# One kernel for a whole four-layer block: the Silu table load moved forward, one step's decays moved behind the experts, masks in front of scans

## The chip, the cores and the metric

The kernel runs on one core of one Trainium2 chip. The metric is the device time of one execution in microseconds (us). Before the change it was 776.55 us, the median of three runs (776.54 to 776.77). Engines are named as in the profile: PE is the tensor engine, PEld its weight loads, DVE the vector engine, ACT the scalar engine, POOL GpSimd, SP the engine that issues the DMAs.

## What is computed

x is [2048, 128]. Four layers follow one another, each adding the layernorm of its result to x:

```
x = x + ln(attention(ln(x)))      # 16 heads of 64, higher-order linear attention, running state
x = x + ln(moe(ln(x)))            # silu(x@w1.T)*(x@w3.T)@w2.T: 8 routed experts (top 2) + 2 shared, hidden 256
x = x + ln(ssm(ln(x)))            # h = h*exp(delta*A) + (delta*x)*B ; y = sum_n h*C ; 16 states per channel
x = x + ln(ffn(ln(x)))            # 2 experts of 8 chosen for the whole sequence, gelu, width 512
```

In the third layer delta = softplus(x @ W_delta), and B and C are x @ W_B and x @ W_C. The state h is carried along all 2048 tokens, one first-order recurrence for each channel and each of the 16 states.

## The kernel before

**Tiles, groups, slots.** The 2048 tokens are 16 tiles of 128 (T tiles), and 8 groups of two tiles. The main loop has 17 slots, s = 0 to 16. Slot s does the attention of tile s and the back half of tile s-1 (`attention_slot`, written once for each engine: L774 for PE, L1246 for ACT, L1682 for DVE). The MoE of group g (`expert_group`) runs behind the odd slots 3, 5, ..., 15 (`EXPERTS_AFTER`, g = 0 to 6), and for g = 7 behind slot 16. The slot after it, an even one, "prepares" the group for the third layer (`PREPARE_IN`): its result is normalised, B, C and delta are made. From slot 5 on each slot also takes four scan steps of the third layer (`STEPS`); slot 16 takes two, and two more follow. A group has eight scan steps (`NH`), each with two of the 16 states, so an odd slot has the steps n = 0 to 3 of a group and an even slot n = 4 to 7. The last two groups (steps 48 to 63) run behind the last experts.

**Who sets the order.** Nothing is scheduled at run time: each engine has one list of instructions in order, and semaphores join them. PE writes into a ring of five PSUM banks (`JOBS`, `bank_of`): a job takes bank (its place in the list) mod 5, and waits until the job five places before it was drained. So `k1` waits for the mask of `b0`, `wt0` and `wt1` for those of `b1` and `b2`, `v0` for that of `b3`, `v1` for the copy of `k0` on ACT, `kt0` for that of `k1`. In a preparing slot PE's list between `wt1` and `v0` also holds the transposes of `x_scan` (`scan_transposes`, L1034), which ACT writes in `group_normed` behind the copy of `k1`.

**One scan step j.** ACT writes two decays, exp(A*delta), into one of two PSUM banks (`decay_step`, L1192). POOL multiplies dx by the spread B (`drive_step`, L628). DVE runs two scans (`scan_step`, L1541). POOL multiplies the result by C (`weighted`) and adds it up (`y_add`, `y_fold`). ACT's `behind_scan(j)` waits for both scans of step j, writes the decays of step j+2 and saves the last state. On ACT `behind(0)` stands between the copies of `q1` and `k0`, `behind(1)` behind that of `v1`, `behind(2)` behind that of `kt1`, and `behind(3)` behind the copy of the attention result (`y_copy`, L1260). B and C come by DMA as 512 KB broadcasts into a ring of three (`spread`).

**DVE's order in a slot**: the state sum; the statistics of a row tile (`row_start`); in a preparing slot `group_sum`; scan step 0; in a preparing slot `group_end` (it writes `m_bias`, L1610, for `x_scan`); the four masks `b0` to `b3` (L1690); `row_sum`; scan steps 1 and 2; `row_end` (c_bias, L1530); the second state sum; the four masks `a0` to `a3`; scan step 3.

**The start of the experts.** ACT copies the group's input (`expert_input`), does `y_copy` and `behind(3)`, loads the Silu table (L1327) and takes the first Silu. PE's first hidden products (L1024 to L1026) need only the input copies and drained banks; those of the second expert wait for `hid`, the product on DVE (L1670) of the first expert's Silu with its gate. Behind the group ACT loads the table with exp and ln again (L1334).

Of the kernel before, what the change touches and what calls it, by code (L numbers as in the profile page):

```python
# [5 lines left out]
P = 128  # L6
D = 128
T = 2048
NT = T // P

W = 512
# [5 lines left out]
NG = NT // GT  # L17
# [6 lines left out]
NH = NS // 2  # L24
LAG = 3
RS = 4
# [107 lines left out]
def sandwich(nc, a, out, bc_dram):  # L134
    with ExitStack() as ctx:
        def sb(name, shape, dt=F32):
            return ctx.enter_context(nc.sbuf_tensor(name, shape, dt))
# [25 lines left out]
        y_sb = sb("y_sb", [P, 2, D])  # L163
        a_stats, a_mv, a_var, a_rstd = sb("a_stats", [P, 6]), sb("a_mv", [P, 2]), sb("a_var", [P, 1]), sb("a_rstd", [P, 1])
        c_stats, c_mv, c_var = sb("c_stats", [P, 6]), sb("c_mv", [P, 2]), sb("c_var", [P, 1])
        c_rstd, c_bias = sb("c_rstd", [P, 1]), sb("c_bias", [P, 1])


        r_stats = sb("r_stats", [P, IT, 6])
# [48 lines left out]
        delta2, dx2 = sb("delta", [P, 2, G]), sb("dx", [P, 2, G])  # L218
        soft = sb("soft", [P, G])
        y_sum = sb("y_sum", [P, W])  # L220
        drive2, hs2, hc2 = [sb(n, [P, 2, W]) for n in ("drive", "hs", "hc")]


        Wr = sb("Wr", [P, E1])
# [70 lines left out]
            return drive2[:, j % 2, :] if j < EARLY else drive_late[:, j % RS, :]  # L295

        def hs_of(j):
            return hs2[:, j % 2, :] if j < EARLY else hs_late[:, j % RS, :]

        def hc_of(j):  # L300
            return hc2[:, j % 2, :] if j < EARLY else hc_late[:, j % RS, :]

        def reuse(j):

            depth = 2 if j < EARLY else RS
            return j - depth if j - depth >= (0 if j < EARLY else EARLY) else None

        def delta_of(g):
# [265 lines left out]
        def _(pool):  # L574
# [26 lines left out]

            def next_row_rstd(t):
                pool.wait_ge(c_var_ready, t + 1)
                pool.tensor_tensor(c_rstd[:], c_var[:], neg_half[:, 0:1], ALU.pow).then_inc(c_rstd_ready, 1)

            def result_rstd(n):
                k = slice(0, GT if n < NG else IT)
# [46 lines left out]
            def y_add(j):  # L654
                g, n = j // NH, j % NH
                pool.wait_ge(hc_done, j + 1)
                if n > 1:
                    pool.wait_ge(y_added, NH * g + n - 1)
                pool.tensor_tensor(y_sum[:], y_sum[:], hc_of(j), ALU.add).then_inc(y_added, 1)  # L659

            def y_fold(g):

                pool.wait_ge(y_added, NH * g + NH - 1)
                pool.tensor_tensor(group_T(g), y_sum[:, 0:G], y_sum[:, G:2 * G], ALU.add).then_inc(y_added, 1)

            def scan_step(j):

                n = j % NH
                weighted(j)
                if n >= 2:  # L670
                    y_add(j - 1)
                if n == NH - 1:
                    y_add(j)
                    y_fold(j // NH)

            def gate_power(g):
                pool.wait_ge(gate_dif, g + 1)
# [3 lines left out]
            for s in range(1, NT + 1):  # L681
                t = s - 2
                g = PREPARE_IN.get(s)
                if g is not None:
                    result_rstd(g)
                if t >= 0:
                    row_rstd(t)
                if g is not None:
                    next_rstd(g)
                steps = STEPS.get(s, [])  # L690
                for i, j in enumerate(steps):
                    if (j + 1) % NH and j + 1 < EARLY:
                        drive_step(j + 1)
                    scan_step(j)
                    if i == 1:
                        next_row_rstd(t)
                    if i == min(2, len(steps) - 1) and s < NT - 1:
                        tile_lower(s + 1)
                if not steps and t >= 0:
                    next_row_rstd(t)  # L700
                if not steps and s < NT - 1:
                    tile_lower(s + 1)
                for i in SPLIT_IN.get(s, ()):
                    lower_part(i)
                if g is not None:
                    delta_x(g)
                    if g * NH < EARLY:
                        drive_step(g * NH)
                if s in EXPERTS_AFTER:
                    gate_power(EXPERTS_AFTER[s])  # L710
            row_rstd(NT - 1)
            for i, j in enumerate(STEPS[NT + 1]):
                if j + 1 < EARLY:
                    drive_step(j + 1)
                scan_step(j)
                if i == 0:
                    next_row_rstd(NT - 1)
            gate_power(NG - 1)
            result_rstd(NG - 1)
            next_rstd(NG - 1)  # L720
            for j in range(EARLY, NSTEP):
# [459 lines left out]
        def _(act):  # L1181
# [28 lines left out]
            def row_normed(t):  # L1210
                act.wait_ge(c_bias_ready, t + 1)
                if t == 0:
                    act.wait_ge(xT_filled, NI)
                if t >= XN:
                    act.wait_ge(moeT_filled, (t - XN) // GT + 1)
                act.activation(xn[:, t % XN, :], x[:, t, :], ACT.Identity, scale=c_rstd[:, 0:1],
                               bias=c_bias[:, 0:1]).then_inc(xn_row_ready, 1)

            def group_normed(g):
                act.wait_ge(m_bias_ready, g + 1)  # L1220
# [25 lines left out]
            def attention_slot(s):  # L1246
# [9 lines left out]
                def behind(i):  # L1256
                    if i < len(steps):
                        behind_scan(steps[i])
# [54 lines left out]
                    expert_input(EXPERTS_AFTER[s])  # L1313
                if not first:
                    y_copy()
                behind(3)
                if prepared is not None:
                    decay_step(NH * prepared)
                    decay_step(NH * prepared + 1)
# [1 line left out]
            def expert_input(g):  # L1321
                act.wait_ge(moeT_filled, g + 1)
                act.activation(xg_hi, bank[MISC][:, 0:G], ACT.Copy).then_inc(xg_hi_ready, 1)
                act.activation(group_T(g), bank[MISC][:, 0:G], ACT.Copy).then_inc(moeT_ready, 1)

            def expert_group(g):
                act.preload_act_table(ACT.Silu)  # L1327
                for i in range(NE):
                    for m in range(2):
                        act.wait_ge(ab_filled, 2 * NE * g + 2 * i + m + 1)  # L1330
                        if i:
                            act.wait_ge(hid_ready, 2 * NE * g + 2 * i + m - 1)
                        act.activation(sil[:, m, :], bank[2 * m][:, 0:G], ACT.Silu).then_inc(sil_ready, 1)  # L1333
                act.preload_act_table_set("natural_log_exp_and_others")  # L1334
# [6 lines left out]
            for s in range(1, NT + 1):  # L1341
                attention_slot(s)
                if s in EXPERTS_AFTER:
                    expert_group(EXPERTS_AFTER[s])
                    if EXPERTS_AFTER[s] == 0:
                        act.wait_ge(ssm_in, 16 * 8)
                        act.activation(expA[:], expA[:], ACT.Exp).then_inc(expA_ready, 1)
                        act.wait_ge(negA_ready, 1)
            for j in STEPS[NT + 1]:
                behind_scan(j)  # L1350
            decay_step(EARLY)
            decay_step(EARLY + 1)
            row_normed(NT - 1)
            expert_input(NG - 1)
            expert_group(NG - 1)
            late = list(range(EARLY, (NG - 1) * NH))
            for j in late[:2]:
                behind_scan(j)
# [87 lines left out]
        def _(dve):  # L1446
# [78 lines left out]

            def row_end(t):
                dve.wait_ge(c_rstd_ready, t + 1)
                if t:
                    dve.wait_ge(xn_row_ready, t)
                dve.scalar_tensor_tensor(out=c_bias[:], in0=c_mv[:, 0:1], scalar=-1.0, in1=c_rstd[:],  # L1530
                                         op0=ALU.mult, op1=ALU.mult).then_inc(c_bias_ready, 1)

            def drive_step(j):
# [7 lines left out]
            def scan_step(j):  # L1541
                n = j % NH
                dve.wait_ge(decay_ready, j + 1)
                wait_drive(dve, j)
                if reuse(j) is not None:
                    dve.wait_ge(state_saved, reuse(j) + 1)
                    dve.wait_ge(hc_done, reuse(j) + 1)
                elif j >= NH:
                    dve.wait_ge(state_saved, j - NH + 1)
                else:  # L1550
                    dve.wait_ge(state_zeroed, 1)
                for u in range(2):
                    dve.tensor_tensor_scan(pair(hs_of(j))[:, u], bank[DECAY[j % 2]][:, u * G:(u + 1) * G],  # L1553
                                           pair(drive_of(j))[:, u], state[:, 2 * n + u:2 * n + u + 1],
                                           ALU.mult, ALU.add).then_inc(scan_done, 1)
# [126 lines left out]
            def attention_slot(s):  # L1682
# [30 lines left out]
                    row_start(t)  # L1713
                if prepared is not None:
                    group_sum(prepared)
                scans(0)
                if prepared is not None:
                    group_end(prepared)
                if not first:
                    for n in range(4):  # L1720
                        masked(f"b{n}", b_T[:, n * W:(n + 1) * W])
                if t >= 0:
                    row_sum(t)
                scans(1, 2)
# [25 lines left out]
            for s in range(NT + 1):  # L1750
                attention_slot(s)
                if s in EXPERTS_AFTER:
                    expert_group(EXPERTS_AFTER[s])
                    if EXPERTS_AFTER[s] == 0:
                        dve.wait_ge(expA_ready, 1)
                        dve.tensor_scalar(negA[:], expA[:], -1.0, None, ALU.mult).then_inc(negA_ready, 1)
            row_start(NT - 1)
            delta_sum(NG - 2)
            scan_step(STEPS[NT + 1][0])
            row_sum(NT - 1)  # L1760
            scan_step(STEPS[NT + 1][1])
            row_end(NT - 1)
            split_x(NG - 1)
            expert_group(NG - 1)


# [213 lines left out]
```

## Time and profile before

| | |
|---|---|
| median of three runs | 776.55 us |
| the profiled execution | 775.08 us |
| its span, first to last instruction | 773.3 us |
| PE busy | 653.0 us, 84% |
| DVE, ACT, POOL busy | 507.6, 352.9, 317.0 us |
| mean granted TensorE clock | 0.925 |

Busy times are shares of the span. The granted clock is the share of TensorE's full 2.4 GHz that it was given; 0.50 is 1.2 GHz. Idle time in a trace row, in brackets, is that of the row's engine just ahead of it, with what ended it.

### The profile page before, as it was taken

What the parts mean: (1) busy time and instruction counts of PE and PEld (TensorE: products, weight loads), DVE (VectorE), ACT (ScalarE), POOL (GpSimd) and SP (SyncE); (2) the same over time, 40 slices, a digit from 0 to 9 for tenths busy, and PEclk for the clock granted to TensorE, in tenths of its full rate; (3) what the DMA queues carried; (4) which work ended last, traced back from release to release, by engine and by line L of the source; (5) the groups of instructions that cost most, each with busy time, mean ns of one, the idle gap of its engine ahead of it and who ended that gap; (6) DMA issues with size and microseconds to landing.
All of it is one profiled execution on the core that took longest, in us unless ns stands there. A gap on an engine that the chain in (4) does not pass through costs nothing. (4 is left out here: it accounts for less than half of the span.)

```text
span 773.3 us, 18010 instructions
## 1 busy us (share of the span) xinstructions
PE 653.0 (84%) x6992; PEld 577.0 (75%) x6992; DVE 507.6 (66%) x1343; ACT 352.9 (46%) x803; POOL 317.0 (41%) x312
## 2 busy tenths in 40 slices
PE   4999799989998999899989998998973946644994
PEld 4888798889788978897888888887973934433773
DVE  6558564665766675666656676757664699466896
ACT  3543235543563356336533653456234354263451
POOL 3033201430673068217812771367055056331764
PEclk9999899999999999999999999999996969655998
DMA  9300001430332034104410431043116006001000
GB/s 318 104 17 15 1 1 38 108 79 2 98 87 66 2 99 99 54 3 98 121 32 2 116 106 28 9 119 101 24 29 211 10 23 197 0 1 55 1 28 28
DMA packets 35129, 48.86 MB, mean 63 GB/s; under 512 B 3810, under 2 KB 16740, under 8 KB 34660
## 3 DMA queue, kind: packets, MB, share of 16 engines
q1 hardware_dynamic: 35044, 47.71, 22.2%
q8 instruction: 56, 0.92, 0.5%
q14 instruction: 29, 0.24, 0.1%
HBM read 42.20 MB, written 1.31 MB: 56 GB/s over the span
## 5 line engine op out<-in xcount | busy, mean ns | idle before, releaser
L1254 ACT ACTIVATE arena<-bank 128x512 f32<-128x512 f32 x222 | 123.9, 592 | 85.6 <-PE bank L806 39.2
L1333 ACT ACTIVATE arena<-bank 128x256 f32<-128x256 f32 x160 | 60.7, 383 | 130.3 <-PE bank L1026 130.2
L1024 PE MATMUL bank<-arena_r,weights_r 128*128 128x256 f32 x320 | 101.6, 318 | 20.7 <-DVE arena L1670 14.8
L1670 DVE TENSOR_TENSOR arena<-bank,arena 128x256 f32<-128x256 f32 x160 | 67.3, 424 | 77.9 <-ACT arena L1333 77.5
L1026 PE MATMUL bank<-arena_r,weights_r 128*128 128x256 f32 x320 | 94.8, 296 | 0.0
L1025 PE MATMUL bank<-arena_r,weights_r 128*128 128x256 f32 x320 | 94.7, 296 | 0.0
L1004 PE MATMUL bank<-w2T,arena 128*128 128x128 f32 x640 | 88.8, 283 | 0.3
L609 POOL TENSOR_TENSOR r_rstd<-r_var,neg_half 128x2 f32<-128x2 f32 (+1 forms) x16 | 14.4, 898 | 177.0 <-DVE r_var L1496 176.6
L1690 DVE TENSOR_TENSOR arena<-bank,mask 128x512 f32<-128x512 f32 x128 | 79.2, 680 | 7.5 <-PE bank L863 4.5
L1004 PEld LDWEIGHTS bank<-w2T,arena 128*128 128x128 f32 x640 | 82.3, 200 | 1.8 <-DVE arena L1670 1.8
L1024 PEld LDWEIGHTS bank<-arena_r,weights_r 128*128 128x128 f32 x320 | 65.5, 205 | 22.3 <-DVE arena L1670 15.4
L1198 ACT ACTIVATE bank<-delta,negA 128x256 f32<-128x256 f32 x128 | 55.2, 467 | 47.1 <-DVE hs L1553 31.5
L652 POOL TENSOR_TENSOR hc<-hs,bc_ring 128x512 f32<-128x512 f32 x42 | 53.4, 1273 | 54.4 <-DVE hs L1553 54.4
L1553 DVE TENSOR_TENSOR_SCAN hs<-bank,state,drive 128x256 f32<-128x256 f32 x96 | 65.5, 734 | 13.0 <-POOL drive L635 12.3
L1700 DVE TENSOR_TENSOR arena<-bank,arena 128x512 f32<-128x512 f32 x28 | 19.4, 692 | 70.9 <-PE bank L820 70.9
L1025 PEld LDWEIGHTS bank<-arena_r,weights_r 128*128 128x128 f32 x320 | 65.5, 205 | 0.0
L1026 PEld LDWEIGHTS bank<-arena_r,weights_r 128*128 128x128 f32 x320 | 65.4, 204 | 0.0
L635 POOL TENSOR_TENSOR drive<-dx,bc_ring 128x512 f32<-128x512 f32 x48 | 61.7, 1286 | 3.0 <-DMA bc_ring<-bc_rows 2.3
L659 POOL TENSOR_TENSOR y_sum<-y_sum,hc 128x512 f32<-128x512 f32 x42 | 53.3, 1270 | 0.9
L741 POOL TENSOR_TENSOR weights_r<-arena,weights_r 128x512 fp32r<-128x512 f32 x24 | 32.8, 1375 | 22.0 <-DVE weights_r L1908 22.0
L1436 ACT ACTIVATE arena<-bank,b1s 128x512 f32<-128x512 f32 x32 | 22.1, 689 | 34.1 <-PE bank L1161 33.4
L1659 DVE SCALAR_TENSOR_TENSOR arena<-bank,combine,arena 128x128 f32<-128x128 f32 x112 | 34.2, 348 | 3.1
(206 smaller groups left out, 1383.4 us busy)
## 6 DMA issues: line engine op xcount, KB each, us to landing
bc_ring<-bc_rows SPq DMA_DIRECT2D x48, 512.0 KB, 4.8
arena<-bc_rows SPq DMA_DIRECT2D x16, 512.0 KB, 10.1
arena<-arena SPq DMA_DIRECT2D x32, 128.0 KB, 4.9
x<-x_dram SPq DMA_DIRECT2D x4, 256.0 KB, 7.7
weights<-w1T_dram SPq DMA_DIRECT2D x1, 1024.0 KB, 5.9
weights<-w3T_dram SPq DMA_DIRECT2D x1, 1024.0 KB, 8.1
w2T<-w2T_dram SPq DMA_DIRECT2D x1, 1024.0 KB, 10.3
arena<-W_dram SPq DMA_DIRECT2D x4, 256.0 KB, 2.8
```

The lines of the kernel that those rows point to most:

```text
L635: pool.tensor_tensor(pair(drive_of(j)), dx_twice(g), pair(bc_of(j)[:, 0]), ALU.mult)\
L652: pool.tensor_tensor(dst, hs_of(j), bc_of(j)[:, 1], ALU.mult).then_inc(hc_done, 1)
L1004: ins = pe.matmul(b[:, k * P:(k + 1) * P], hid[:, i % 2, m, k * P:(k + 1) * P], w2T[:, e, m, :], start=(k == 0 and m == 0 and i != 1), sto ...
L1024: pe.matmul(ab, w_hi[:, e, part_m], xg_hi, start=True, stop=False)
L1025: pe.matmul(ab, w_hi[:, e, part_m], xg_lo, start=False, stop=False)
L1026: ins = pe.matmul(ab, w_lo[:, e, part_m], xg_hi, start=False, stop=True)
L1198: ins = act.activation(bank[DECAY[j % 2]][:, u * G:(u + 1) * G], delta_of(g), ACT.Exp, scale=negA[:, 2 * n + u:2 * n + u + 1])
L1254: act.activation(dst, bank[bank_of(job)][:], ACT.Copy).then_inc(drained[bank_of(job)], 1)
L1333: act.activation(sil[:, m, :], bank[2 * m][:, 0:G], ACT.Silu).then_inc(sil_ready, 1)
L1553: dve.tensor_tensor_scan(pair(hs_of(j))[:, u], bank[DECAY[j % 2]][:, u * G:(u + 1) * G], pair(drive_of(j))[:, u], state[:, 2 * n + u:2 * n ...
L1670: dve.tensor_tensor(hid[:, i % 2, m, :], bank[2 * m + 1][:, 0:G], sil[:, m, :], ALU.mult)\
L1690: dve.tensor_tensor(dst, bank[bank_of(job)][:], mask[:], ALU.mult)\
```

## The change

Six edits. (1) ACT loads the Silu table at the end of `expert_input`, ahead of `y_copy`, in place of the start of `expert_group`. (2) In slots with experts `behind(3)` is left out on ACT and runs behind the expert group; behind slot 16 the `behind_scan` of the last two steps and the decays of steps 48 and 49 go behind the last experts. (3) DVE does `group_end` and the masks `b0` to `b3` ahead of scan step 0. The ring of scan results `hs` has four buffers in place of two. (4) c_rstd and c_bias get two columns each, so that `row_end` no longer waits for the row normalised just before. (5) POOL does a group's delta*x and first drive ahead of its last two additions and the fold (`group_sum`); group 6's delta*x moves behind the statistics of row 15. (6) Behind slot 16 DVE finishes row 15 ahead of the scans, and splits the experts' input between them.

```
 # POOL
             def scan_step(j):
-                n = j % NH
                 weighted(j)
-                if n >= 2:
+                if 2 <= j % NH < NH - 1:
                     y_add(j - 1)
-                if n == NH - 1:
-                    y_add(j)
-                    y_fold(j // NH)
+            def group_sum(g):
+                y_add(NH * g + NH - 2)
+                y_add(NH * g + NH - 1)
+                y_fold(g)
...
-                if g is not None:
+                if g is not None and g < LATE:
                     delta_x(g)
-                    if g * NH < EARLY:
-                        drive_step(g * NH)
+                    drive_step(g * NH)
+                if steps and steps[-1] % NH == NH - 1:
+                    group_sum(steps[-1] // NH)
...
             row_rstd(NT - 1)
-            for i, j in enumerate(STEPS[NT + 1]):
+            next_row_rstd(NT - 1)
+            delta_x(LATE)
+            for j in STEPS[NT + 1]:
...
 # ACT
-                behind(3)
+                if s not in EXPERTS_AFTER:
+                    behind(3)
...
                 act.activation(group_T(g), bank[MISC][:, 0:G], ACT.Copy).then_inc(moeT_ready, 1)
+                act.preload_act_table(ACT.Silu)
             def expert_group(g):
-                act.preload_act_table(ACT.Silu)
...
                     expert_group(EXPERTS_AFTER[s])
+                    for j in STEPS.get(s, [])[3:]:
+                        behind_scan(j)
...
+            row_normed(NT - 1)
+            expert_input(NG - 1)
+            expert_group(NG - 1)
             for j in STEPS[NT + 1]:
                 behind_scan(j)
             decay_step(EARLY)
             decay_step(EARLY + 1)
-            row_normed(NT - 1)
-            expert_input(NG - 1)
-            expert_group(NG - 1)
...
 # DVE
             def row_end(t):
-                if t:
-                    dve.wait_ge(xn_row_ready, t)
+                if t >= 2:
+                    dve.wait_ge(xn_row_ready, t - 1)
...
-                if reuse(j) is not None:
-                    dve.wait_ge(state_saved, reuse(j) + 1)
-                    dve.wait_ge(hc_done, reuse(j) + 1)
+                if reuse(j, RS) is not None:
+                    dve.wait_ge(state_saved, reuse(j, RS) + 1)
+                    dve.wait_ge(hc_done, reuse(j, RS) + 1)
...
                     group_sum(prepared)
-                scans(0)
                 if prepared is not None:
                     group_end(prepared)
                 if not first:
                     for n in range(4):
                         masked(f"b{n}", b_T[:, n * W:(n + 1) * W])
+                scans(0)
...
             row_start(NT - 1)
+            row_sum(NT - 1)
+            row_end(NT - 1)
             delta_sum(NG - 2)
             scan_step(STEPS[NT + 1][0])
-            row_sum(NT - 1)
+            split_x(NG - 1)
             scan_step(STEPS[NT + 1][1])
-            row_end(NT - 1)
-            split_x(NG - 1)
             expert_group(NG - 1)
```

## Rows read from the trace of the kernel before

**Rows 1.** PE's waits from 115 to 600 us: in total, times, longest.
```profile
PE bank L1024 <- DVE arena L1670: 14.8, 6, 2.5
PE bank L838 <- DVE arena L1690: 8.4, 10, 1.0
```
**Rows 2.** Timeline, experts behind slot 9: start us, us, engine, line, output, inputs [idle].
```profile
311.33 0.28 ACT L1265 ACTIVATE y_sb<-bank 128x128 f32<-128x128 f32 x1 [3.23 <-PE bank L965]
312.43 0.88 ACT L1198 ACTIVATE bank<-delta,negA 128x256 f32<-128x256 f32 x2 [0.82 <-DVE hs L1553]
313.45 1.28 ACT L1327 ACT_TABLE_LOAD   x1
315.16 0.76 DVE L1670 TENSOR_TENSOR arena<-bank,arena 128x256 f32<-128x256 f32 x2 [2.85 <-ACT arena L1333]
315.64 0.39 PE L1024 MATMUL bank<-arena_r,weights_r 128*128 128x256 f32 x1 [2.48 <-DVE arena L1670]
...
319.55 0.36 PE L1024 MATMUL bank<-arena_r,weights_r 128*128 128x256 f32 x1
...
321.87 0.36 PE L1024 MATMUL bank<-arena_r,weights_r 128*128 128x256 f32 x1
```
**Rows 3.** A stretch of the same experts: length, busy PE, PEld, DVE, ACT, POOL, clock, DMA.
```profile
317.00:319.50 2.50, 2.50 (x14) 2.50 (x13) 1.40 (x7) 0.74 (x2) 0.00 (x0) 0.50 0.27 54
```
**Rows 4.** Timeline, ACT in slot 10, right behind those experts.
```profile
342.63 1.08 ACT L1254 ACTIVATE arena<-bank 128x512 f32<-128x512 f32 x2 [3.40 <-PE bank L806]
```
**Rows 5.** Timeline, slot 10 (preparing) around scan step 0.
```profile
346.54 1.39 DVE L1553 TENSOR_TENSOR_SCAN hs<-bank,state,drive 128x256 f32<-128x256 f32 x2
...
347.29 1.28 POOL L635 TENSOR_TENSOR drive<-dx,bc_ring 128x512 f32<-128x512 f32 x1
...
347.85 0.73 DVE L1610 SCALAR_TENSOR_TENSOR m_bias<-m_mv,m_rstd 128x2 f32<-128x2 f32 x1
...
348.50 2.47 DVE L1690 TENSOR_TENSOR arena<-bank,mask 128x512 f32<-128x512 f32 x4
...
348.96 0.58 ACT L1254 ACTIVATE arena<-bank 128x512 f32<-128x512 f32 x1
...
350.74 0.87 ACT L1222 ACTIVATE x_scan<-x,m_bias,m_rstd 128x128 f32<-128x128 f32 x2
...
351.66 0.44 PE L752 MATMUL bank<-ident,x_scan 128*128 128x128 f32 x2 [0.57 <-ACT x_scan L1222]
```
**Rows 6.** Timeline, a short DVE step behind a POOL result, slot 8.
```profile
281.58 1.23 DVE L1530 SCALAR_TENSOR_TENSOR c_bias<-c_mv,c_rstd 128x1 f32<-128x1 f32 x1 [1.84 <-POOL c_rstd L604]
```
**Rows 7.** Timeline, slot 11 (odd) around scan step 0 and the experts' transposes.
```profile
369.98 2.06 PE L863 MATMUL bank<-arena 64*128 64x128 f32 x32
...
371.87 1.39 DVE L1553 TENSOR_TENSOR_SCAN hs<-bank,state,drive 128x256 f32<-128x256 f32 x2 [2.45 <-POOL drive L635]
...
373.18 2.46 DVE L1690 TENSOR_TENSOR arena<-bank,mask 128x512 f32<-128x512 f32 x4
...
374.29 2.19 ACT L1254 ACTIVATE arena<-bank 128x512 f32<-128x512 f32 x4
...
376.69 1.29 ACT L1254 ACTIVATE arena<-bank 128x512 f32<-128x512 f32 x2 [0.22 <-PE bank L840]
...
382.16 0.44 PE L752 MATMUL bank<-ident,xn 128*128 128x128 f32 x2
```
**Rows 8.** Timeline, ACT in slot 5.
```profile
148.56 3.56 ACT L1254 ACTIVATE arena<-bank 128x512 f32<-128x512 f32 x6 [1.08 <-PE bank L840]
```
**Rows 9.** Timeline, slot 16 and the start of the last experts.
```profile
578.91 0.56 POOL L604 TENSOR_TENSOR c_rstd<-c_var,neg_half 128x1 f32<-128x1 f32 x1
...
591.83 0.69 PE L752 MATMUL bank<-ident,xn 128*128 128x128 f32 x2 [9.51 <-ACT xn L1216]
...
593.80 0.58 PE L1024 MATMUL bank<-arena_r,weights_r 128*128 128x256 f32 x1 [1.28 <-DVE arena_r L1589]
```
**Rows 10.** Groups by line, the whole span: count, busy us, mean ns, idle before.
```profile
L604 POOL TENSOR_TENSOR c_rstd<-c_var,neg_half 128x1 f32<-128x1 f32 x16 | 8.8, 551 | 10.8 <-DVE c_var L1524 10.8
```

More of the change, by code:

```diff
@@ L165, in sandwich @@
         c_stats, c_mv, c_var = sb("c_stats", [P, 6]), sb("c_mv", [P, 2]), sb("c_var", [P, 1])
-        c_rstd, c_bias = sb("c_rstd", [P, 1]), sb("c_bias", [P, 1])
+        c_rstd, c_bias = sb("c_rstd", [P, 2]), sb("c_bias", [P, 2])
         r_stats = sb("r_stats", [P, IT, 6])
@@ L220, in sandwich @@
         y_sum = sb("y_sum", [P, W])
-        drive2, hs2, hc2 = [sb(n, [P, 2, W]) for n in ("drive", "hs", "hc")]
+        drive2, hc2 = [sb(n, [P, 2, W]) for n in ("drive", "hc")]
+        hs4 = sb("hs", [P, RS, W])
         Wr = sb("Wr", [P, E1])
@@ L297, in hs_of, with reuse @@
         def hs_of(j):
-            return hs2[:, j % 2, :] if j < EARLY else hs_late[:, j % RS, :]
+            return hs4[:, j % RS, :] if j < EARLY else hs_late[:, j % RS, :]
         def hc_of(j):
             return hc2[:, j % 2, :] if j < EARLY else hc_late[:, j % RS, :]
-        def reuse(j):
-            depth = 2 if j < EARLY else RS
+        def reuse(j, depth=None):
+            if depth is None:
+                depth = 2 if j < EARLY else RS
             return j - depth if j - depth >= (0 if j < EARLY else EARLY) else None
@@ L603, in next_row_rstd @@
                 pool.wait_ge(c_var_ready, t + 1)
-                pool.tensor_tensor(c_rstd[:], c_var[:], neg_half[:, 0:1], ALU.pow).then_inc(c_rstd_ready, 1)
+                pool.tensor_tensor(c_rstd[:, t % 2:t % 2 + 1], c_var[:], neg_half[:, 0:1], ALU.pow).then_inc(c_rstd_ready, 1)
             def result_rstd(n):
@@ L715, in _ @@
                 scan_step(j)
-                if i == 0:
-                    next_row_rstd(NT - 1)
             gate_power(NG - 1)
+            group_sum(LATE - 1)
             result_rstd(NG - 1)
@@ L1215, in row_normed @@
                     act.wait_ge(moeT_filled, (t - XN) // GT + 1)
-                act.activation(xn[:, t % XN, :], x[:, t, :], ACT.Identity, scale=c_rstd[:, 0:1],
-                               bias=c_bias[:, 0:1]).then_inc(xn_row_ready, 1)
+                act.activation(xn[:, t % XN, :], x[:, t, :], ACT.Identity, scale=c_rstd[:, t % 2:t % 2 + 1],
+                               bias=c_bias[:, t % 2:t % 2 + 1]).then_inc(xn_row_ready, 1)
             def group_normed(g):
@@ L1527, in row_end @@
                 dve.wait_ge(c_rstd_ready, t + 1)
-                if t:
-                    dve.wait_ge(xn_row_ready, t)
-                dve.scalar_tensor_tensor(out=c_bias[:], in0=c_mv[:, 0:1], scalar=-1.0, in1=c_rstd[:],
+                if t >= 2:
+                    dve.wait_ge(xn_row_ready, t - 1)
+                dve.scalar_tensor_tensor(out=c_bias[:, t % 2:t % 2 + 1], in0=c_mv[:, 0:1], scalar=-1.0,
+                                         in1=c_rstd[:, t % 2:t % 2 + 1],
                                          op0=ALU.mult, op1=ALU.mult).then_inc(c_bias_ready, 1)
```

## The prediction

> **What bounds the kernel now.** The page comes first: PE is busy 84% of the span and no other engine over 66%. Then the waits of PE alone, over the stretch that the change touches [rows 1]: six waits for DVE's hidden product at the second expert of a group, 14.8 us, and ten for a mask at the projection `k1`, 8.4 us. Then the timeline around one wait of each kind. The reader is to see there who is late, and who stands behind it in the same queue: all slots of a kind look alike, so one stands for all.
>
> At the start of the experts [rows 2] ACT copies y at 311.33, waits for scan step 3, writes two decays (0.88), and loads the Silu table (1.28, from 313.45). DVE's product can only follow, at 315.16, and PE has stood 2.48 us. PE then restarts its second expert at 315.64, the third at 319.55, the fourth at 321.87. The usual pitch is so 2.32 us, and the second expert took 3.91: the granted clock fell to 0.50, 1.2 GHz [rows 3], after PE had idled. An idle stretch of 2.48 us so costs 2.48 + 1.59.
>
> **Silu table and decays moved (edits 1, 2).** The load moves into ACT's 3.23 us of idle ahead of the y copy [rows 2]; the decays and the state copy (0.88 + 0.2) leave. Silu then follows PE's first products, done by about 311.9. DVE becomes the last: its scans of step 3 end just ahead of 312.43, where the decays start now, and its product (0.76 for two) gives PE the first half by 312.8 and the second by 313.2. PE wants them at 313.16, where it now goes idle, and half a group later. So the whole wait goes, with 0.3 us to spare, and with it the clock's fall: 4.07 us a group, six groups (the first isn't one of the six, as its start hangs on the split of the weights on POOL): **-24.4 us**. Bounds: 2.5 each if the clock still falls, 4.1 each if all goes.
> Behind the group the moved decays and state copy (1.1 us) and the same table load stand in front of the next w0 copy, where ACT idles 3.40 us [rows 4]: nothing, with 2.3 us of cover left. Without that cover it would be 1.1 a group.
>
> **Masks ahead of scan 0, preparing slots (edit 3).** The masks are what PE waits for at `k1`, so the intent is plain. But two things hang on the order. First, `group_end` now stands directly behind `group_sum` and waits for POOL's m_rstd. POOL starts its next drive at 347.29, the moment m_rstd is done, and m_bias ends at 348.58, with that drive [rows 5]. The same small operation behind c_rstd takes 1.23 us under a drive [rows 6] and 0.16 where POOL rests. So m_bias ends at 348.58 in either order, the masks start at 348.50 in either order, and PE's 0.7 us at `k1` stays.
> The Trainium skill, GPSIMD Engine Reference, Specifications, says that GpSimd and VectorE share their SBUF interfaces and that VectorE instructions with two SBUF inputs contend for them. The trace agrees: m_bias has two such inputs and is held, the masks read PSUM and are not. Were it free instead, m_bias would be over at 347.5 and the stall worked out next would be 1.1 us shorter; this speaks against the change.
> Second, ACT's `behind(0)` sits between the copies of q1 and k0 and waits for scan 0. Scan 0 starts at 346.54 now and the k0 copy 2.42 us later, 348.96. In odd slots it is 2.42 too (371.87 to 374.29) [rows 7]. With the masks first, scan 0 starts at 348.50 + 2.40 = 350.90, and the k0 copy at 353.32, 4.36 later. Queued behind it on ACT are k0, k1 (0.53 each), then x_scan (0.87): done at 355.2. PE's transposes of x_scan, now at 351.66 after a wait of 0.57, start at 355.27: **+3.6 us a slot**, and PE idles 4.2 us there. v0, v1, kt and all later jobs stand behind them in PE's order; nothing shortens the slot again.
> An idle stretch of 4.2 us is longer than the 2.48 that brought the clock down, so I expect 0.50 here too. The price seen is 1.59 for a low stretch that began after PE's restart; here it begins before. Between 0 (the clock holds) and 3.2 (twice the stretch) I take 2.0. Five slots (6 to 14): 5 x 5.6 = **+28.0 us**, bounds 5 x 2.5 and 5 x 6.8.
>
> **Masks ahead of scan 0, odd slots.** Here scan 0 waits 2.45 us for the drive, which edit 5 takes off the path: three POOL operations (1.27, 1.27, 0.72) go behind it, so it ends 3.3 earlier and nothing on DVE waits for it. The masks start 1.2 us after PE's b products start, as they do in slot 5, so at 369.98 + 1.2 = 371.2 in place of 373.18, and PE's 0.96 at `k1` goes. But scan 0 moves to 371.2 + 2.4 = 373.6 and the k0 copy to 376.0, 1.7 later [rows 7]. `v1` needs that copy: it starts 376.65, where it starts 376.49 now, so the 0.96 is given back there. The four copies (2.19) and v0, v1 then run without the 0.22 wait, 1.27 us later than now; 0.5 of this goes in waits that ACT has behind them now. Its row copy xn, which PE's transposes at 382.16 need, comes at about 382.65: PE +0.5, the copies of the experts' input, `split_x` and the masks a0 to a3 +0.8. The experts start **+0.7 us**. Slot 5 has no wait for a drive now, and its k0 copy starts at 148.56 [rows 8]; by the same steps (masks at 146.8, scan at 149.2) it starts at 151.6 and the experts' transposes wait 2.1 us. Together 5 x 0.7 + 2.1 = **+5.6 us**, bounds 0 and, if the 1.6 us idle ahead of v1 lowers the clock too, +15.
>
> **Slot 16 and the last experts (edits 2, 4, 5, 6).** PE has 9.51 us idle there until row 15 is normalised, and the experts start at 593.80 [rows 9]. Now row 15 waits for scans, drives and the decays of four steps. After: the masks start as now, scan 44 comes 4.3 us later, and POOL behind it: c_rstd of row 14, now 578.91 [rows 9], at about 581.8. Then row 15: statistics 0.7, a_rstd 0.55 [rows 10], sum and statistics 1.1, c_rstd 0.55, c_bias 0.2, copy 0.5: done at 586.4 against 591.8. **-5.4 us**; without the lateness of POOL it would be -7.3, and with half of it lost to the table load, which now runs beside the split, -2.7. The scans of step 46 and 47 lie in the gap. The decays of 48 and 49, with the states 2.1 us, go behind the last experts, where DVE has about 3 us of other work first: nothing, 2.1 if that is gone.
>
> **Edits that cost nothing themselves.** The four hs buffers and the two columns of c_rstd and c_bias remove waits that end no idle time in the trace; the fold on POOL comes later, behind the drive, and only the tail reads it. SP's spreads wait for POOL's products: each is issued some 3 us later, behind the shifted scan, and the drive that needs it (three steps on) still leads its scan by over 3 us.
>
> **The sum.** -24.4 + 28.0 + 5.6 - 5.4 = +3.8 us. The profiled execution took 775.08 (span 773.3), so 778.9; the median of the runs lies 1.5 above it, which gives **780.4 us**.
>
> **The rivals.**
> A. *As above*: 5 preparing slots stall and lose clock. 50%, 776 to 786.
> B. *The stall is there, but the clock holds* (or m_bias slips in ahead of the drive): 5 x 2.0 less, 770.4. For it: PE passes other waits near 1 us at full clock. Against: 2.48 us sufficed six times. 20%. This is the faster side.
> C. *ACT isn't in the way*, the late scan costs nothing: -24.4 - 5.4, and 0.96 in five odd slots: 742. Against it stands the order itself. 5%.
> D. *The clock falls at the experts all the same*, or the waits move to the next product: 1.6 less in six groups, 790. For it: the spare time is only 0.3 us. 10%.
> E. *The odd slots lose clock at v1 too*: +1.6 in six, 790. Against: idle stretches near 1.5 us in slot 16 left the clock at 1.00. 8%.
> The rest, 7%, is clock falls in some of the five slots only, 772 to 777.
>
> The range is 770 to 790: it takes in A, most of B and the near half of D and E. A difference under 0.2% (1.55 us) can't be told from none here. Faster is B, C and a part of the rest: 0.28. Same is the low edge of A and a part of the rest: 0.12. Slower is the rest of A, D and E: 0.60.
>
> **What would show it.** Right: PE's wait for the hidden product gone and the clock at 1.00 at the experts' starts; a wait of some 4 us of PE for x_scan in slots 6 to 14 with the clock at 0.50 behind it; ACT's k0 copies 4.4 (even) and 1.7 us (odd) later against PE's b products; m_bias at 1.2 us; the last experts some 5 us earlier against slot 16. Wrong: x_scan in time, which would mean that ACT isn't held by scan 0, or a low clock at the second expert still.

## The result, and the profile after

The changed kernel takes 783.39 us (782.81 to 784.41, four runs), the kernel before 776.54 us beside it (776.20 to 776.77): 1.009 times as long, 95% interval 1.0072 to 1.0107, so 6.9 us slower. The forecast was 780.4 us, with a range of 770 to 790. The profiled executions are 775.08 us (span 773.3) before and 784.41 us (span 782.6) after. The page after, its span line and section 1:

```profile
span 782.6 us, 18007 instructions
PE 656.2 (84%) x6992; PEld 575.5 (74%) x6992; DVE 510.6 (65%) x1343; ACT 350.3 (45%) x803; POOL 316.7 (40%) x312
```

The shares are almost those of before; the totals say nothing of a change that trades one wait for another. PE's waits do (115 to 610 us; total, times, longest), and they answer to [rows 1]:

```profile
PE bank L758 <- ACT x_scan L1228: 21.0, 6, 4.1
PE bank L844 <- ACT arena L1260: 8.4, 6, 1.4
PE bank L1030 <- DVE arena L1681: 4.0, 6, 0.7
PE bank L758 <- ACT xn L1222: 3.7, 1, 3.7
PE bank L844 <- DVE arena L1701: 3.6, 5, 0.7
```

Line numbers are those of the changed kernel. The hidden product fell from 14.8 to 4.0, the masks (L1701) from 8.4 to 3.6. New at the top are x_scan, once 0.57 a slot, and `v1`'s wait for the k0 copy (L844 on L1260).

To see what each wait costs with its clock, I measured the steps from one y copy on ACT to the next table load, and on to the next y copy: slots and expert groups, free of the start-up. Microseconds against before, in one profiled execution each:

```
                       forecast   after
experts 1 to 6           -24.4    -18.2   (2.94 to 3.15 a group)
slots 6, 8, 10, 12, 14   +28.0    +24.6   (4.50 to 5.76 a slot)
slot 5                    +2.1     +2.0
slots 7, 9, 11, 13, 15    +3.5     +1.1   (0.20 to 0.23 a slot)
slot 16, last experts     -5.4     -3.8
sum                       +3.8     +5.7
```

(The groups behind slots 5 to 15 are counted; the sum is one of rounded terms.) The rest of the 9.3 us between the spans is mostly a start-up that took 2.6 us longer ahead of slot 1, in code that the change leaves alone (the medians lie only 6.9 apart), and 0.9 in the tail.

**A preparing slot.** Timeline of the kernel after, slot 10, as [rows 5]:

```profile
352.85 1.28 POOL L637 TENSOR_TENSOR drive<-dx,bc_ring 128x512 f32<-128x512 f32 x1
352.91 1.23 DVE L1621 SCALAR_TENSOR_TENSOR m_bias<-m_mv,m_rstd 128x2 f32<-128x2 f32 x1 [0.82 <-POOL m_rstd L616]
354.07 2.47 DVE L1701 TENSOR_TENSOR arena<-bank,mask 128x512 f32<-128x512 f32 x4
...
356.46 1.37 DVE L1564 TENSOR_TENSOR_SCAN hs<-bank,state,drive 128x256 f32<-128x256 f32 x2
...
357.95 0.87 ACT L1204 ACTIVATE bank<-delta,negA 128x256 f32<-128x256 f32 x2 [6.11 <-DVE hs L1564]
...
358.86 1.06 ACT L1260 ACTIVATE arena<-bank 128x512 f32<-128x512 f32 x2
...
360.74 0.69 PE L758 MATMUL bank<-ident,x_scan 128*128 128x128 f32 x2 [4.08 <-ACT x_scan L1228]
```

The chain reads from top to bottom: m_bias held until the drive is nearly done, masks, scan 0, the decays of `behind(0)`, for which ACT stood 6.11 us, and only then the k0 copy and x_scan. The k0 copy starts 2.40 us after the scan. Windows of the kernel after (length, busy PE, PEld, DVE, ACT, POOL, clock, DMA) behind the same wait in slot 8, behind this one, behind the wait at `v1` in slot 11, and in the experts behind slot 11:

```profile
285.00:287.80 2.80, 2.80 (x9) 1.34 (x8) 1.27 (x3) 2.27 (x7) 2.80 (x4) 0.50 0.74 170
288.60:290.00 1.40, 1.40 (x21) 1.07 (x21) 0.28 (x1) 1.36 (x5) 1.40 (x2) 1.00 0.08 23
361.00:366.00 5.00, 5.00 (x15) 3.15 (x15) 2.61 (x3) 3.46 (x10) 5.00 (x6) 0.50 0.53 132
...
388.50:390.50 2.00, 2.00 (x24) 1.74 (x24) 1.56 (x3) 2.00 (x5) 2.00 (x3) 1.00 0.60 159
...
401.00:403.00 2.00, 1.68 (x15) 1.49 (x13) 1.79 (x7) 0.77 (x2) 0.96 (x1) 1.00 0.45 106
```

With a wait of the same length the clock was at 0.50 for some 3.4 us in slots 6, 8, 12 and 14, and for some 6.8 us in slot 10, from 360.0, ahead of PE's restart, to 366.8. Slot 10 is the one with +5.76.

**An expert group.** Timeline of the kernel after, experts behind slot 11:

```profile
398.15 0.28 ACT L1271 ACTIVATE y_sb<-bank 128x128 f32<-128x128 f32 x1 [1.71 <-PE bank L971]
...
400.67 1.29 POOL L661 TENSOR_TENSOR y_sum<-y_sum,hc 128x512 f32<-128x512 f32 x1
...
401.07 0.92 DVE L1640 TENSOR_TENSOR hit<-logit,top 128x16 f32<-128x16 f32 x1
...
403.33 0.39 PE L1030 MATMUL bank<-arena_r,weights_r 128*128 128x256 f32 x1 [0.65 <-DVE arena L1681]
...
405.67 0.36 PE L1030 MATMUL bank<-arena_r,weights_r 128*128 128x256 f32 x1
```

The second expert starts on time, at full clock. One product later PE waits 0.65 us: a routing step of DVE, 0.17 us elsewhere, took 0.92 while POOL's addition ran, and the hidden product stands behind it. The clock stayed at 1.00 at the start of all six groups.

**The last experts.** Timeline of the kernel after, as [rows 9]:

```profile
598.15 0.69 PE L758 MATMUL bank<-ident,xn 128*128 128x128 f32 x2 [3.69 <-ACT xn L1222]
...
600.12 0.58 PE L1030 MATMUL bank<-arena_r,weights_r 128*128 128x256 f32 x1 [1.28 <-DVE arena_r L1600]
...
608.94 2.71 POOL L661 TENSOR_TENSOR y_sum<-y_sum,hc 128x512 f32<-128x512 f32 x2
609.32 0.94 DVE L1653 TENSOR_SCALAR gate<-gate 128x2 f32<-128x2 f32 x1
610.29 0.17 DVE L1654 RECIPROCAL gate<-gate 128x2 f32<-128x2 f32 x1
610.49 1.18 DVE L1655 TENSOR_TENSOR gate<-gate 128x2 f32<-128x2 f32 x1
...
613.55 0.39 PE L1030 MATMUL bank<-arena_r,weights_r 128*128 128x256 f32 x1 [1.80 <-DVE arena L1681]
```

PE's wait for row 15 is 3.69 us in place of 9.51; but the two additions of the moved `group_sum` now run beside the routing of the last experts, and PE stands 1.80 us there. Two of the routing steps are held (0.94 and 1.18 us, elsewhere 0.16); the reciprocal between them is not.

### The profile page after: what moved, and what is told of

Read it like the earlier page. It is cut to its first block and busy times, and to the rows that moved or that the text cites. A ratio compares the mean times of both kernels' runs of the same rounds, so it can differ in the third digit from the quotient of the medians.

```text
span 782.6 us, 18007 instructions
## 1 busy us (share of the span) xinstructions
PE 656.2 (84%) x6992; PEld 575.5 (74%) x6992; DVE 510.6 (65%) x1343; ACT 350.3 (45%) x803; POOL 316.7 (40%) x312
## 5 line engine op out<-in xcount | busy, mean ns | idle before, releaser
L1260 ACT ACTIVATE arena<-bank 128x512 f32<-128x512 f32 x222 | 122.3, 598 | 82.4 <-PE bank L812 33.9
L1030 PE MATMUL bank<-arena_r,weights_r 128*128 128x256 f32 x320 | 99.1, 310 | 12.1 <-DVE arena L1681 5.8
L1701 DVE TENSOR_TENSOR arena<-bank,mask 128x512 f32<-128x512 f32 x128 | 79.3, 680 | 19.9 <-PE bank L869 14.6
L1032 PE MATMUL bank<-arena_r,weights_r 128*128 128x256 f32 x320 | 92.2, 288 | 0.0
L1031 PE MATMUL bank<-arena_r,weights_r 128*128 128x256 f32 x320 | 92.1, 288 | 0.0
L1010 PE MATMUL bank<-w2T,arena 128*128 128x128 f32 x640 | 85.3, 276 | 0.3
L1010 PEld LDWEIGHTS bank<-w2T,arena 128*128 128x128 f32 x640 | 78.4, 192 | 1.8 <-DVE arena L1681 1.8
L1030 PEld LDWEIGHTS bank<-arena_r,weights_r 128*128 128x128 f32 x320 | 62.9, 197 | 14.9 <-DVE arena L1681 7.1
L637 POOL TENSOR_TENSOR drive<-dx,bc_ring 128x512 f32<-128x512 f32 x48 | 61.3, 1277 | 14.8 <-DMA bc_ring<-bc_rows 14.2
L1031 PEld LDWEIGHTS bank<-arena_r,weights_r 128*128 128x128 f32 x320 | 63.0, 197 | 0.0
L1032 PEld LDWEIGHTS bank<-arena_r,weights_r 128*128 128x128 f32 x320 | 62.7, 196 | 0.0
```

The costliest lines, as they stand in the source:

```text
L637: pool.tensor_tensor(pair(drive_of(j)), dx_twice(g), pair(bc_of(j)[:, 0]), ALU.mult)\
L1010: ins = pe.matmul(b[:, k * P:(k + 1) * P], hid[:, i % 2, m, k * P:(k + 1) * P], w2T[:, e, m, :], start=(k == 0 and m == 0 and i != 1), sto ...
L1030: pe.matmul(ab, w_hi[:, e, part_m], xg_hi, start=True, stop=False)
L1031: pe.matmul(ab, w_hi[:, e, part_m], xg_lo, start=False, stop=False)
L1032: ins = pe.matmul(ab, w_lo[:, e, part_m], xg_hi, start=False, stop=True)
L1260: act.activation(dst, bank[bank_of(job)][:], ACT.Copy).then_inc(drained[bank_of(job)], 1)
```

## The experiments

The theory: edits 1 and 2 free the experts; the masks ahead of scan 0 (edit 3) cost more than that, as ACT's k0 copy stands behind `behind(0)` in its queue. The rivals: the late scan is harmless and something else costs; m_bias held by POOL is the main cost; the clock, not the wait, is what was gained or lost. Lengths of slots and groups are from one profiled execution of each version, and are compared with those of the same slots before.

**e1: scan 0 first again, all else as changed.**

```
@@ DVE, attention slot
+                scans(0)
                 if prepared is not None:
                     group_end(prepared)
...
-                scans(0)
```

> The changed kernel with one edit undone: DVE does scan step 0 ahead of m_bias and the masks again (all else stays, the four hs buffers too). Theory (the late scan holds ACT's copy of k0, and behind it x_scan): the five waits of PE for x_scan of 4.1 us fall to 0.6, the clock stays at 1.00 behind them, slot 5 gets its 2.0 us back: 783.4 - 24.6 - 2.0 - 0.8 = 756; and since the first drive now comes early, scan 0 of the odd slots no longer waits for it, PE's wait at k1 of 0.96 us goes in five slots: 751 to 756. Rival (the masks' place is harmless and POOL's new order or the decays behind the experts make the prepared slots longer): within 3 us of 783.

Measured: 745.91 us (743.88 to 746.40), ratio to before 0.9606 (0.9565 to 0.9648). Timeline of e1, slot 10:

```profile
334.56 1.39 DVE L1564 TENSOR_TENSOR_SCAN hs<-bank,state,drive 128x256 f32<-128x256 f32 x2
335.87 0.73 DVE L1621 SCALAR_TENSOR_TENSOR m_bias<-m_mv,m_rstd 128x2 f32<-128x2 f32 x1
...
336.53 2.47 DVE L1701 TENSOR_TENSOR arena<-bank,mask 128x512 f32<-128x512 f32 x4
336.98 0.58 ACT L1260 ACTIVATE arena<-bank 128x512 f32<-128x512 f32 x1
...
339.68 0.44 PE L758 MATMUL bank<-ident,x_scan 128*128 128x128 f32 x2 [0.56 <-ACT x_scan L1228]
```

The k0 copy runs in the time of the masks, and x_scan is back at 0.56. The five preparing slots fall exactly to the length of before, so the order of the two calls alone costs them 24.6 us. It came out 5 us below the expected band. The odd slots are 1.45 us shorter than before each, where the band allowed 0.96 at most: scan 0 no longer waits for its drive [rows 7] and nothing takes that back. And the last experts gain 5.5 in place of 3.8. The order of masks and scan is so worth 37.5 us (783.39 - 745.91): 24.6 in the preparing slots, 10.5 in slot 5 and the odd ones and 1.8 at the end are 36.9 of them.

**e2: the order of the change kept, `behind(0)` taken out of the way on ACT.**

```
@@ ACT, attention slot
-                behind(0)
                 copy("k0", k_tok[:, 0:W])
...
                 copy("v1", v_tok[odd][:, W:2 * W])
+                behind(0)
                 behind(1)
```

> The changed kernel, masks first, but ACT's wait for scan step 0 (with its decays and state copy) stands behind the copy of v1 in place of ahead of that of k0, in the slots 5 to 15. Theory (it is this wait in ACT's queue): PE's wait for x_scan falls from 4.1 to about 0.6 us, that for the copy of k0 at v1 from 1.4 to 0, and the time to 752 to 762, the width being what scan step 2 costs, whose decays are now made later. Rival (m_bias, held by POOL's drive until the drive ends, is what makes x_scan late): the waits stay near 4 us and the time above 775.

Measured: 760.23 us (758.15 to 763.04), ratio 0.9784 (0.9732 to 0.9837): 23.2 us below the changed kernel with its masks still first. The x_scan entry of PE's waits in e2, and then its timeline in slot 10:

```profile
PE bank L758 <- ACT x_scan L1228: 3.4, 6, 0.6
```

```profile
347.15 0.87 ACT L1228 ACTIVATE x_scan<-x,m_bias,m_rstd 128x128 f32<-128x128 f32 x2
...
352.63 0.70 PE L1052 MATMUL bank<-xT,W_delta 128*128 128x256 f32 x2 [1.15 <-ACT bc_sb L1240]
352.64 1.39 DVE L1564 TENSOR_TENSOR_SCAN hs<-bank,state,drive 128x256 f32<-128x256 f32 x2 [1.55 <-ACT bank L1204]
```

That shows that the late scan makes x_scan late through ACT's queue: nothing of PE reads scan 0. Against e1 some 14 us are not won back. The preparing slots still take 2.3 us more than before (slot 14 1.2): a scan waits 1.55 us for decays that come late now, PE waits 1.15 us for a copy of ACT (L1240) and, in all but slot 14, 1.1 us more for another. At the experts PE waits 0.9 to 2.0 us in place of 0.65. That these are the price of e2's own late decays, and not a second harm of the late scan, was not tested. The clock stayed at 1.00 behind the waits of 1.15 us.

**e3: edits 1 and 2 alone (of edit 2 the part in the loop), in the kernel before.**

```
@@ ACT
-                behind(3)
+                if s not in EXPERTS_AFTER:
+                    behind(3)
...
+                act.preload_act_table(ACT.Silu)
             def expert_group(g):
-                act.preload_act_table(ACT.Silu)
...
                     expert_group(EXPERTS_AFTER[s])
+                    for j in STEPS.get(s, [])[3:]:
+                        behind_scan(j)
```

> The kernel before with two edits only: the Silu table loaded behind the copies of the experts' input, and the decays and state copy of step 3 behind the experts in the loop's slots. Theory: six groups get back what the changed kernel's six groups show, 3.0 us each, or up to 4.1 where the DVE step that POOL's addition held doesn't fall on it: 776.5 - 18 to - 24.5 = 752 to 758.5, clock 1.00 at the experts' starts. Rival (the decays behind the experts delay the next slot and eat the gain): 765 to 776.

Measured: 757.46 us (756.41 to 758.03), ratio 0.9748 (0.9706 to 0.9791). The groups gain 3.1 to 3.2 us each, a little more than in the full change (2.94 to 3.15); no slot changes. The two top waits of PE in e3, beside [rows 1]:

```profile
PE bank L838 <- DVE arena L1693: 8.4, 10, 1.0
PE bank L1024 <- DVE arena L1673: 4.0, 6, 0.7
```

The rest of 0.7 us a group is so not edit 3's doing: it stays with the old order of the slot too.

**e4: edit 3 alone, in the kernel before.**

```
@@ DVE, attention slot
-                scans(0)
                 if prepared is not None:
                     group_end(prepared)
...
+                scans(0)
@@ hs: a ring of RS = 4 buffers in place of 2
```

> The kernel before with one edit only: m_bias and the masks ahead of scan step 0, and the four hs buffers. Theory: the whole loss is in this edit: five preparing slots 4.9 us each, slot 5 2.0, the other odd slots 0.2 to 0.7: 776.5 + 24.6 + 2 + 1 to 3.5 = 804 to 807, the experts' waits of 2.5 us unchanged. Rival (the loss needs the other edits, such as the decays that come later or POOL's order): under 785.

Measured: 804.38 us (802.91 to 807.49), ratio 1.0367 (1.0315 to 1.0419). The two top waits of PE in e4:

```profile
PE bank L754 <- ACT x_scan L1224: 21.0, 6, 4.1
PE bank L1026 <- DVE arena L1672: 14.8, 6, 2.5
```

The old wait at the experts stands untouched beside the new one, and the new one has the length that it has in the full change. The edits hardly touch each other: e3 is 18.5 us below the 775.93 measured beside it for the kernel before and e4 28.4 above, 9.9 together, against 6.9 for the whole change. Of the 3 us between, 2 lie from slot 16 to the end of the last experts, where edits 4 to 6 and the rest of edit 2 act; no run tries those by themselves.

**e5: of edits 1 and 2 the decays only; the Silu load stays at the start of the experts.**

```
@@ ACT (the kernel before)
-                behind(3)
+                if s not in EXPERTS_AFTER:
+                    behind(3)
...
+                    for j in STEPS.get(s, [])[3:]:
+                        behind_scan(j)
```

> The kernel before with the decays and the state copy of step 3 moved behind the experts, and the Silu table still loaded at the start of the expert group, behind the copy of y. It splits the 3.2 us a group that both edits together gave back. Theory (the wait is a sum of late parts, and what is left of it is too short to bring the clock down): the load then ends 1.1 to 1.3 us earlier than before the change, PE waits 0.6 to 1.4 us in place of 2.5, and the clock stays at 1.00, so 1.2 to 1.9 plus 1.6 less the 0.65 that POOL's addition costs: 760 to 766. Rival (any wait at this place brings the clock down, or the load is the larger part): 768 to 772.

Measured: 756.83 us (755.38 to 757.77), ratio 0.9766 (0.9715 to 0.9816): the same as e3. Timeline of e5, experts behind slot 9:

```profile
306.29 0.28 ACT L1265 ACTIVATE y_sb<-bank 128x128 f32<-128x128 f32 x1 [3.22 <-PE bank L965]
306.58 1.28 ACT L1328 ACT_TABLE_LOAD   x1
307.88 0.66 ACT L1334 ACTIVATE arena<-bank 128x256 f32<-128x256 f32 x2
308.29 0.76 DVE L1673 TENSOR_TENSOR arena<-bank,arena 128x256 f32<-128x256 f32 x2 [1.00 <-ACT arena L1334]
308.77 0.39 PE L1024 MATMUL bank<-arena_r,weights_r 128*128 128x256 f32 x1 [0.62 <-DVE arena L1673]
```

The load runs while PE computes the first expert. PE then waits 0.62 us here instead of 0.65 us a product later, and the clock holds (1.00 from 306 to 315 us). I had expected the load to keep a part of the price; once the decays were out of the way, moving it was worth nothing. What brings the gain is that `behind(3)` no longer stands ahead of Silu in ACT's queue: 0.82 us of wait for scan step 3, 0.88 of decays, and the state copy [rows 2]. No run moves the load without the decays.

**e6: e1, with POOL's late additions held until the routing is over.**

```
@@ POOL
-                if 2 <= j % NH < NH - 1:
+                if 2 <= j % NH < NH - 1 and j % NH != 3:
                     y_add(j - 1)
...
                     gate_power(EXPERTS_AFTER[s])
+                    if steps:
+                        pool.wait_ge(acc_done, (E0 + 1) * EXPERTS_AFTER[s] + 2)
+                        y_add(steps[2])
...
             gate_power(NG - 1)
+            pool.wait_ge(acc_done, (E0 + 1) * (NG - 1) + 2)
             group_sum(LATE - 1)
```

> The kernel with scan step 0 ahead of the masks (745.9), with POOL's addition of step n = 2 in the loop's expert slots, and the last two additions and the fold of group 5, held back until the second expert's result is added up on DVE. Theory (DVE's small routing steps on two SBUF inputs are held while POOL's 1.27 us additions run, and PE waits for the product behind them, 0.65 us in six groups and 1.8 in the last): 745.9 - 3.9 - 1.8 = 740 us, PE's waits for the hidden product 0. Rival (the routing steps are late in any case because they now start earlier against the logits): within 1.5 us of 745.9.

Measured: 738.91 us (737.36 to 740.75), ratio 0.9530 (0.9479 to 0.9581), 7.0 us below e1. The two top waits of PE in e6 (100 to 600 us):

```profile
PE bank L762 <- ACT x_scan L1232: 12.9, 7, 9.5
PE bank L848 <- DVE arena L1705: 3.6, 5, 0.7
```

The wait for the hidden product is off the list. (The 9.5 us lie at 594 us, behind the last experts; e1 has the same wait at 599. The other six are 0.57 each.) The groups gain 3.72 to 3.98 us each against before (e1: 2.99 to 3.26) and the last one 7.4 (e1: 5.5). The step that took 0.92 takes 0.18 here at most. So the 0.65 us a group and the 1.80 at the end were DVE's steps held by POOL, shown by taking the overlap away; against e1 they are 6.2 of the 7.0 us.

**e7: e6, with POOL's first drive held until m_bias is done.**

```
@@ POOL
                     next_rstd(g)
+                    pool.wait_ge(m_bias_ready, g + 1)
```

> The kernel of e6_additions_late, where POOL in addition waits for m_bias before its drive in the preparing slots. Theory (m_bias takes 0.16 us where POOL doesn't run and is held to 0.73 by the drive): m_bias at 0.16, the masks 0.45 us earlier in six slots and PE's wait at k1 0.26 in place of 0.71: 2.2 us less than e6. Rival (POOL's own chain, 0.8 us later, becomes what the slot waits for): not faster than e6, or slower by up to 4 us.

Measured: 736.72 us (734.56 to 737.74), ratio 0.9509 (0.9461 to 0.9558), the fastest version, some 39 us below before. Timeline of e7, a preparing slot:

```profile
331.94 0.13 DVE L1626 SCALAR_TENSOR_TENSOR m_bias<-m_mv,m_rstd 128x2 f32<-128x2 f32 x1
331.99 2.48 DVE L1706 TENSOR_TENSOR arena<-bank,mask 128x512 f32<-128x512 f32 x4
```

m_bias takes 0.13 us, the masks follow at once, PE's 0.7 us at `k1` goes, and each preparing slot is 0.60 shorter. By the medians that is 2.2 us; the intervals of e6 and e7 overlap, and the slots of the profiled executions carry the claim.

**e8: the same wait of POOL in the changed kernel.** The edit is that of e7.

> The changed kernel, masks first, where POOL waits for m_bias before its drive in the preparing slots. It tests the hold on m_bias where it was part of the forecast: free of it, m_bias ends 1.1 us earlier, masks and scan step 0 start 1.1 us earlier, and PE's wait for x_scan is 3.0 in place of 4.1 us in five slots: 783.4 - 5.5 = 778. If shorter idle also shortens the low clock behind it, down to 772. Rival (the masks wait for PE's b products and not for m_bias): within 1.5 us of 783.4.

Measured: 776.82 us (774.45 to 778.96), ratio 1.0024 (0.9999 to 1.0050), 6.6 below the changed kernel. The top wait of PE in e8:

```profile
PE bank L759 <- ACT x_scan L1229: 20.6, 6, 4.0
```

The time came out within 1.2 us of what was expected, by another way than expected: the wait stays 4.0 and does not fall to 3.0, as PE's `k1` wait of 0.7 us goes at the same time and PE arrives earlier. The preparing slots are 0.6 to 1.4 us shorter. So m_bias held by POOL is a real cost of the changed kernel, but in these five slots a fifth of what the scan behind the masks costs (4.7 against 24.6 us).

## Why the prediction came out as it did

The time lay 3.0 us above the forecast, and the likeliest case (A) is the one that came. The terms of the sum account for 1.9 of the 3.0; the tail, which the sum left out, was 0.9 longer. By its steps:

1. **Experts, -24.4 forecast, -18.2 measured: the term that was mis-sized.** The wait at the second expert and its clock fall went, as said. The step that failed is "the whole wait goes, with 0.3 us to spare": it looked at the scans and the product, and left out that DVE has the routing steps to do right there and that POOL's addition runs beside them. The held step took 0.92 us in place of 0.17, and a wait of 0.65 us came back one product later. e6 took the overlap away and gained 0.7 us a group. Other parts of the sum had used the same effect (m_bias at 1.23 us), only this one not. The rest of the miss (4.07 forecast, 3.0 + 0.7 found) is in part that PE starts its experts 0.1 to 0.2 us later against the y copy. It does so in e1 too, but not in e3, so neither the table load nor the order of masks and scan brings it; what does was not tested. Nor was it seen that the table load adds nothing: in e5 the decays alone bring all of the gain, where the prediction moved both and priced them as one.

2. **Preparing slots, +28.0 forecast, +24.6 measured.** The stall is 4.08 us where 4.2 were forecast, in the place, with the queue behind `behind(0)` and the clock of 0.50 as described; e2 and e4 confirm the cause from both sides. The 2.0 for the clock was a choice between 0 and 3.2. In four slots it turned out lower: 4.50 to 4.89 in all less 3.5 of stall leaves 1.0 to 1.4. Only slot 10, with its long low stretch, shows 5.76, 2.2 above the stall. What makes the one low stretch longer than the others at the same wait stays open.

3. **Slot 5, +2.1 forecast, +2.0 measured; odd slots, +0.7 each forecast, +0.2 measured.** The waits at `v1` are there (1.41 us each), and the clock was 1.00 behind all six: rival E did not come. The 0.5 us too much would lie in the copies and row steps behind, which had more slack than was summed; this was not taken apart. e1 shows what the step could not: with scan 0 first and the drive early the odd slots would be 1.45 us shorter than before, so that the new order costs 1.65 us in each, not 0.2.

4. **Last experts, -5.4 forecast, -3.8 measured.** Row 15 came on time: PE's transposes start, with the later origin of slot 16 taken off, at 586.0 where 586.4 was worked out. Then 1.80 us went again at the routing, held by the moved additions. It is the same omission as in point 1. e6 gives it back, on top of what the old order gives: -7.4, where e1 had -5.5.

5. **m_bias under the drive in either order**: as forecast, 1.23 us, and the `k1` wait of 0.7 us remains [rows 5]. The bound given for it, a stall 1.1 us shorter if it were free, is disproved by e8 in that form: the slots got 0.6 to 1.4 us shorter, but not through that wait.

Points 1 and 2 missed in opposite directions, +6.2 and -3.4, and the small terms nearly cancel (-2.5 and +1.6). The closeness of the total owes something to that.

Rivals B and E are settled by the clock in the windows (0.50 behind x_scan, 1.00 behind `v1`). C is settled by e2 and e4. D in its first form (the clock falls at the experts) didn't come, in its second (the wait moves to the next product) it did, without the clock: it costs the 0.65 us, where D put 1.6.

On the held steps the Trainium skill (GPSIMD Engine Reference, Specifications) names the shared SBUF interfaces and the VectorE instructions with two SBUF inputs. The runs agree and add the size: a step of 0.13 to 0.17 us takes up to 1.23 us, while the reciprocal, with one input, keeps its 0.17 beside POOL's addition. Keeping three such places free is worth 9 us (e6 7.0, e7 2.2). On the table load, the Trainium skill (ScalarE: Activation LUTs, What ACT_TABLE_LOAD costs) has 1283 ns for the load and 1380 ns more for the drain. The load in e5 takes 1.28 us, and Silu starts 0.02 us behind its end; no drain shows there, and the measurement decides.

## What to carry to other kernels

Before moving work ahead of a step, list who waits for that step in an in-order queue and what stands behind *that* instruction: here nothing of PE read scan 0, and yet 2.4 us of masks ahead of it cost 37 us, since ACT's PSUM copies queue behind the decays that need it. Where a wait is freed by moving two things, try each alone: here the decays alone had all of the gain, and the load on top of them none. Keep GpSimd's long elementwise work away from the moments in which VectorE does short, critical steps on SBUF, and look for such overlaps at the new place of everything that is moved.

## What the runs showed of the hardware

- The same wait of PE, 4.08 us, came with a stretch at the clock of 0.50 that lasts some 3.4 us in slots 6, 8, 12 and 14 and some 6.8 us in slot 10. It begins 0.7 us ahead of PE's restart in slot 10 and 0.5 ahead in slot 12, at the restart in slot 6, and 1.1 and 0.6 us after it in slots 8 and 14. In the kernel before, each of the six waits of 2.46 to 2.48 us at the experts came with one of some 3.4 us too. Behind the `v1` waits of 1.41 us and the wait of 1.80 us at the last experts the clock stayed at 1.00.
- A short DVE step with two inputs in SBUF that meets a running 128x512 operation of POOL ends about when that operation does: m_bias 0.73 us when it starts 0.56 after the drive [rows 5], 1.23 when it starts 0.06 after it, 0.13 when there is none. A reciprocal of 128x2, with one input, took 0.17 beside such an operation; a TENSOR_SCALAR, also with one, took 0.94.
- An ACT table load takes 1.28 us; at the start of the experts, beside PE's first expert and with the decays out of its way, it moved the time by nothing that e3 and e5 can tell apart.
- The start-up ahead of slot 1 differed by 2.6 us between two profiled executions, in code that both kernels share; medians of the kernel before were 776.54, 775.93 and 775.42 beside the three sets of runs. Differences of 2 us between kernels are better read from the slots than from the total.
